# Scores, attention and messages in four units a row instead of 13 groups of four tiles

**Trace summary.** How to read it: one execution, slowest core, us unless ns; L and a number is a source line. 1 busy time by engine, 2 the same in 40 slices (tenths; PEclk the granted TensorE clock), 3 DMA queues, 4 the chain that set the end, 5 groups by cost and what they waited for, 6 DMA issues and landing times. The chain is left out here.

```text
span 6469.3 us, 252412 instructions
## 1 busy us (share of the span) xinstructions
PE 4315.1 (67%) x77257; PEld 3766.6 (58%) x77552; DVE 5422.2 (84%) x15996; ACT 2820.2 (44%) x10366; POOL 2093.7 (32%) x2033
## 2 busy tenths in 40 slices
PE   3566638996884887266665555556666666488887
PEld 3456537885884665255555444546666666377776
DVE  7999989996558888688888788878888888899887
ACT  0000007775884666165655555541111111277665
POOL 0355520003663666044444444433233323000000
PEclk6677769998997999666666655667777777699999
DMA  7500008995884999199999999987777777488886
GB/s 309 231 0 0 0 8 312 336 336 173 250 251 164 345 346 345 37 312 299 296 301 289 280 283 280 285 253 243 240 239 234 236 240 242 149 312 304 308 295 228
DMA packets 1198213, 1551.17 MB, mean 240 GB/s; under 512 B 372186, under 2 KB 701814, under 8 KB 1191720
## 3 DMA queue, kind: packets, MB, share of 16 engines
q1 hardware_dynamic: 1146408, 1496.07, 69.3%
q0 software_dynamic: 51584, 52.90, 2.5%
HBM read 903.11 MB, written 645.39 MB: 239 GB/s over the span
## 5 line engine op out<-in xcount | busy, mean ns | idle before, releaser
L723 POOL DMA_INDIRECT edge_rows<-p_ranked_rows,p_ranked_index x686 | 715.0, 1042 | 863.0 <-DMA p_ranked_rows<-in_edge_attr 657.3
L931 ACT CAST p_conv_counts<-p_conv_psA 128x512 bf16<-128x512 f32 x1274 | 732.8, 586 | 239.4 <-PE p_conv_psA L952 198.1
L1405 ACT ACTIVATE p_ranked_unused<-p_ranked_psR 128x128 bf16<-128x128 f32 x2548 | 674.1, 287 | 0.0
L964 PE MATMUL p_conv_acc<-table,p_conv_counts 128*128 128x192 bf16 x5096 | 633.6, 246 | 57.2 <-DVE sums L911 57.2
L131 DVE TENSOR_TENSOR p_conv_hot<-iota_twice,by_dst 128x512 bf16<-128x512 bf16 x1862 | 640.7, 415 | 7.9 <-PEq L104 4.5
L723 POOL DMA_INDIRECT edge_rows<-p_attend_rows,p_attend_index x338 | 345.1, 1021 | 788.5 <-DMA p_attend_rows<-in_edge_attr 694.7
L1567 ACT ACTIVATE p_attend_msg<-p_attend_logit 128x16 f32<-128x16 f32 x637 | 135.2, 216 | 1036.8 <-DVE p_attend_logit L1530 686.6
L1429 PE MATMUL p_ranked_psQK<-qm,p_ranked_sel 128*128 (+1 forms) x7644 | 482.0, 188 | 155.7 <-DMA p_ranked_hot<-kept_src 56.8
L952 PE MATMUL p_conv_psA<-p_conv_hot 128*128 128x128 bf16 x5096 | 550.8, 219 | 40.4 <-DMA p_conv_hot<-kept_dst 26.3
L1598 PE MATMUL p_attend_acc<-p_attend_msg,p_attend_hot_src 128*128 128x204 bf16 x2548 | 455.4, 317 | 177.9 <-DVE sums L1557 130.2
L1586 PE MATMUL p_attend_psV<-kv,p_attend_sel 128*128 128x64 bf16 x7644 | 436.9, 218 | 190.3 <-DVE p_attend_msg L1539 189.9
(11 more groups left out here) (290 smaller groups left out, 12474.1 us busy)
## 6 DMA issues: line engine op xcount, KB each, us to landing
kept_dst<-p_conv_hot SPq DMA_DIRECT2D x637, 256.0 KB, 2.3
kept_src<-p_layer_hot SPq DMA_DIRECT2D x637, 256.0 KB
p_ranked_nodes<-slot_rows SPq DMA_DIRECT2D x637, 256.0 KB, 5.6
kept_sel<-p_ranked_sel SPq DMA_DIRECT2D x637, 256.0 KB, 5.2
p_attend_sel<-kept_sel SPq DMA_DIRECT2D x637, 256.0 KB, 3.9
p_message_hot<-kept_dst SPq DMA_DIRECT2D x637, 256.0 KB, 5.5
p_conv_hot<-kept_dst SPq DMA_DIRECT2D x343, 256.0 KB
edge_rows<-sums SPq DMA_DIRECT2D x7, 11648.0 KB, 95.3
```

The costliest lines, as they stand in the source:

```text
L723: eng.indirect_dma_start(k.edge_rows, bass.IndirectOffsetOnAxis(self.index[b][:, t:t + 1], 0), self.rows[b][:, t, :], None, bounds_check=k ...
L931: eng.copy(flat(counts[counts_of[b]][:]), psA[bank_of[b]][:]).then_inc(copied, 1)
L964: last = eng.matmul(acc[:, 0:3 * width].rearrange("p (a n c) -> p a n c", a=1, n=3), counts[counts_of[b]][:, j, :], table[:, inner, :, 0:w ...
L1405: last = eng.activation(unused[:, three[b], t, :], psR[two[b]][:].rearrange("p (q s m) -> p q s m", s=P, m=2) [:, t // 2, :, t % 2], ACT.R ...
```

**Timings so far.**

| | before |
|---|---|
| median of three runs | 6469.55 us |
| the profiled execution, its span | 6471.33 us, 6469.3 us |
| busy: TensorE, VectorE, ScalarE, GpSimd | 67%, 84%, 44%, 32% of the span |
| mean granted TensorE clock | 0.782 |
| moved by DMA | 1551.17 MB, mean 240 GB/s |

**Task.**

```python
# layer 2: attention, 4 heads, keys of 8 and values of 16 (s = source, t = target of an edge)
compat = einsum('ehd,ehd->eh', q[s] * QK_SCALE * deg[s] ** -0.5, k[t])
ex     = exp(compat - segment_max(compat, s)[s])
attn   = ex / (segment_sum(ex, s)[s] + 1e-16)
out    = segment_sum(v[t] * attn[..., None], s)
# layer 3: messages
aggr   = segment_sum(relu(h[src] + edge_attr), dst)
out    = relu(relu((h + aggr) @ W1.T + b1) @ W2.T + b2) @ W3.T + b3
# layers 0 and 1: a two-step graph convolution; a message (h[row] * h[col]) @ W2.T + h[col] @ W1.T
```

**Change tried.** Three stages take a row in four units of 14, 12, 14 and 12 tiles. Each VectorE instruction covers a unit; only the ranks are still counted four tiles at a time, and the spread of the scores becomes three instructions. Buffers become fewer and longer, partly in tensors that lie free (`hidden`, `wide`). Lags are counted in units. Each half row has a PSUM bank of its own and is added to the sums on its own. The numbers of the two ends lie tile by tile in memory, so that a unit's are one contiguous stretch a partition; layer 1 stores the one-hots of the source alone.

```diff
+                        if keep_to is not None:
+                            eng.wait_ge(hot_ready, row * (2 * NB) + (2 * b + 2))
+                            eng.sem_inc(issuing, 1)
+                            eng.dma_start(keep_to[bass.ds(row, 1), :, b * BT * P:(b + 1) * BT * P]
+                                          .rearrange("a p c -> p (a c)"), hots[:, BT * P:]).then_inc(stored[b], 16)
...
+UNITS = ((0, 14), (14, 26), (26, 40), (40, SLOTS))
+NU = len(UNITS)
+LONGEST = max(end - first for first, end in UNITS)
+HALF = UNITS[2][0]
...
+    return row * NU + (NU + u + 1)
...
 def ranked_max_phase(nc, k, moved):
...
-        sel = [ph.sb(f"sel{i}", [P, 2, BT, P], BF16) for i in range(7)]
...
+        sel = [ph.sb(f"sel{i}", [P, LONGEST, 2, P], BF16) for i in range(2)]
...
+                    eng.dma_start(nodes[u % 2][:, 0:n * 2 * P],
+                                  k.slot_rows[bass.ds(row * SLOTS + first, n), :, :].rearrange("t w e -> (t w e)")
+                                  .unsqueeze(0).to_broadcast([P, n * 2 * P])).then_inc(nodes_in[u], 16)
...
+                def select(row, u):
+                    n = size(u)
+                    eng.wait_ge(nodes_in[u], row * 16 + 16)
+                    eng.wait_ge(gathered, by_unit(row, u - 2))
+                    eng.wait_ge(sel_kept[(u - 2) % NU], row * 16 + (32 if u >= 2 else 16))
+                    eng.tensor_scalar(sel[u % 2][:, 0:n, :, :].rearrange("p t w e -> p (t w e)"),
+                                      nodes[u % 2][:, 0:n * 2 * P], k.lane[:], None, ALU.is_equal)\
+                       .then_inc(sel_ready, 1)
...
-                staged(eng, (0, select), (2, score), (4, tops_of), (2, scatter))
+                staged(eng, (0, select), (1, score), (2, tops_of), (1, scatter), n=NU)
...
-                staged(eng, (3, scatter), (0, prefix), (0, gather))
...
+                staged(eng, (2, scatter), (0, gather), (0, prefix), n=NU)
...
 def attend_first_phase(nc, k, moved):
...
-                staged(eng, (0, lower), (2, message), (5, add_row))
+                staged(eng, (0, lower), (1, message), (3, add_half), n=NU)
...
-                staged(eng, (0, lower), (0, gather), (4, scatter))
+                staged(eng, (0, lower), (0, gather), (2, scatter), n=NU)
...
 def message_first_phase(nc, k):
...
+        msg = [ph.sb(f"msg{u}", [P, room], F32)[:] for u in range(2)] + \
+              [k.wide[:].rearrange("p c d -> p (c d)")[:, n * room:(n + 1) * room] for n in range(2)]
+        thirds = ph.sb("thirds", [P, D], F32)
+        psT = ph.ps("psT", [P, 2 * 1024], BF16)
+        psG = [ph.ps(f"psG{i}", [P, 1024], F32) for i in range(2)]
+        acc = [ph.ps(f"acc{i}", [P, 512], F32) for i in range(2)]
...
+                def add(row, u):
+                    n, half = size(u), u // 2
+                    at = UNITS[u][0] - half * HALF
+                    eng.wait_ge(gathered, by_unit(row, u))
+                    eng.wait_ge(made, by_unit(row, u - 2))
...
+                    eng.tensor_tensor(raw[u % 2][:, 0:n * D], psG[u % 2][:, 0:n * D], flat(edge[half][:, at:at + n, :]),
+                                      ALU.add).then_inc(added, 1)
+
+                def part_rests(row, u):
+
+                    eng.wait_ge(made, by_unit(row, u))
+                    eng.tensor_tensor(part(u, 1), part(u, 0), upper_halves(part(u, 0)), ALU.subtract)\
                        .then_inc(rest_made, 1)
...
+                    eng.tensor_tensor(upper_halves(part(u, 2)), part(u, 1), upper_halves(part(u, 1)), ALU.subtract)\
+                       .then_inc(parted, 1)
...
-                staged(eng, (0, add), (1, part_rests), (3, add_row))
...
+                staged(eng, (0, add), (1, part_rests), (3, add_half), n=NU)
...
-                staged(eng, (0, copy), (2, rectify))
...
+                staged(eng, (0, copy), (1, rectify), n=NU)
...
+                def turn(row, u):
+                    eng.wait_ge(copied, by_unit(row, u - 1))
...
+                def gather(row, u):
+                    eng.wait_ge(copied, by_unit(row, u))
+                    eng.wait_ge(added, by_unit(row, u - 2))
...
+                def scatter(row, u):
+                    half = u // 2
+                    eng.wait_ge(parted, by_unit(row, u))
...
-                staged(eng, (0, turn), (1, gather), (5, scatter))
+                staged(eng, (1, gather), (0, turn), (2, scatter), n=NU)
```

More of the change, by code:

```diff
@@ L735, in rows_phase @@
     with Phase(nc, "rows") as ph:
-        rows = ph.sb("rows", [P, 2, full + 1, P], BF16)
+        rows = ph.sb("rows", [P, full + 1, 2, P], BF16)
         psT = ph.ps("psT", [P, 2, 3 * 1024], BF16)
@@ L765, in _ @@
                 eng.wait_ge(copied, 4)
[L766 to L770, removed]
+                eng.dma_start(k.slot_rows[0:full * P, :, :].rearrange("(n p) w e -> p n (w e)", p=P),
+                              rows[:, 0:full, :, :].rearrange("p n w e -> p n (w e)")).then_inc(stored, 16)
+                eng.dma_start(k.slot_rows[full * P:MAIN, :, :].rearrange("p w e -> p (w e)"),
+                              rows[0:rest, full, :, :].rearrange("p w e -> p (w e)")).then_inc(stored, 16)
+                eng.wait_ge(stored, 32)
 def in_rounds(nc, k, first, later, final=None):
@@ L791, in done, with staged, steps @@
     return row * NB + (NB + b + 1)
-def staged(eng, *stages):
-    def steps(row, before, last=NB):
+def staged(eng, *stages, n=NB):
+    def steps(row, before, last=n):
         for b in range(last):
@@ L859, in sum_phase @@
         moving = Moving(ph, k, *moved) if moved is not None else None
-        stored = [ph.sem(f"stored{b}", 16) for b in range(NB)] if keep is not None else None
+        keeping = keep is not None or keep_to is not None
+        stored = [ph.sem(f"stored{b}", 16) for b in range(NB)] if keeping else None
         came = [ph.sem(f"came{b}") for b in range(NB)] if kept is not None else None
@@ L1231, in _, with by_unit, tiles_of, chunk_at @@
                 staged(eng, (1, turn), (2, gather), (5, scatter))
+UNITS = ((0, 14), (14, 26), (26, 40), (40, SLOTS))
+NU = len(UNITS)
+LONGEST = max(end - first for first, end in UNITS)
+HALF = UNITS[2][0]
+def by_unit(row, u):
+    return row * NU + (NU + u + 1)
+def tiles_of(u):
+    return range(UNITS[u][0], UNITS[u][1])
+def chunk_at(row, s):
+    return bass.ds(s, 1) if s < CH else bass.ds(row, 1)
+SUBS = [(u, a, min(a + BT, end)) for u, (first, end) in enumerate(UNITS) for a in range(first, end, BT)]
@@ L1234, in upper_halves, with by_sub @@
+NS = len(SUBS)
+assert NS % 2 == 0 and all(first % 2 == 0 for first, end in UNITS)
+def by_sub(row, n):
+    return row * NS + (NS + n + 1)
 def upper_halves(words):
-    return words.rearrange("p n t d -> p (n t d)").bitcast(BF16)
+    return words.bitcast(BF16).rearrange("p (e two) -> p e two", two=2)[:, :, 1]
 def ranked_max_phase(nc, k, moved):
-    (seven, back7), (four, back4), (three, back3), (two, back2) = (buffers(n) for n in (7, 4, 3, 2))
-    wide = RANKS * H
+    wide, qd = RANKS * H, H * DH
@@ L1252, in ranked_max_phase @@
[L1252 to L1258, removed]
+        hot = [ph.sb(f"hot{u}", [P, (b - a) // 2, P, 2], BF16) for u, (a, b) in enumerate(UNITS)]
@@ new lines, in ranked_max_phase @@
+        unused = [ph.sb(f"unused{i}", [P, BT, P], BF16) for i in range(2)]
+        rank_hot = [ph.sb(f"rank_hot{i}", [P, 3, LONGEST, RANKS], BF16) for i in range(2)]
+        spread = [ph.sb(f"spread{i}", [P, 3 * LONGEST, RANKS, H], BF16) for i in range(2)]
+        absent = [ph.sb(f"absent{i}", [P, LONGEST, RANKS], BF16) for i in range(2)]
+        scores = [ph.sb(f"scores{i}", [P, HALF * H], F32) for i in range(2)]
+        tops, top = ph.sb("tops", [P, NU, H], F32), ph.sb("top", [P, H], F32)
@@ L1259, in ranked_max_phase @@
+        psQK = [ph.ps(f"psQK{i}", [P, 1024], F32) for i in range(2)]
         psR = [ph.ps(f"psR{i}", [P, BT * P], F32) for i in range(2)]
         psX = [ph.ps(f"psX{i}", [P, 512], F32) for i in range(2)]
[L1261 to L1268, removed]
+        hot_in, nodes_in = ([ph.sem(f"{n}{u}") for u in range(NU)] for n in ("hot_in", "nodes_in"))
+        sel_kept = [ph.sem(f"sel_kept{u}", 16) for u in range(NU)]
@@ L1401, in read_ranks @@
-                def read_ranks(row, b):
-                    eng.wait_ge(prefixed, done(row, b))
-                    eng.wait_ge(rank_read, done(row, b - back3[b]))
-                    for t in range(BT):
-                        last = eng.activation(unused[:, three[b], t, :], psR[two[b]][:].rearrange("p (q s m) -> p q s m", s=P, m=2)
-                                              [:, t // 2, :, t % 2], ACT.Relu, bias=-OWN,
-                                              accum_out=rank[three[b]][:, t:t + 1])
-                    last.then_inc(ranked, 1)
@@ L1410, in copy_scores, with copy_query, read_ranks @@
-                def copy_scores(row, b):
-                    half = half_of(b)
-                    first, end = HALVES[half]
```

(153 more changed lines are left out.)

456 lines of the change are left out of this document (211 added, 245 removed).

**Outcome.** The kernel now needs 3.4% less time.

The kernel after takes 6255.36 us (median of four runs, 6252.57 to 6258.40) against 6472.08 us before on the same chip: a ratio of 0.9662, 95% interval 0.9644 to 0.9679, some 217 us less. The profiled execution has a span of 6255.5 us; 6385 us had been forecast, in a range from 6130 to 6680.

The account below looks back on a forecast made before the run. VectorE was taken as busiest in the four changed stages, with DMA queues close in layer 1 and the scores. 6470 - 615 + 545 = 6400 us, put at 6385 for shrinking row-end waits; range 6130 to 6680.

Parts of the forecast that it names:

- the sum of the gains: Layer 1, scores and attention: fewer, longer VectorE instructions and fewer stored bytes were to save 615 us together.
- the wait at the end of each row: Row ends: these waits were to shrink too, so 6385 us was predicted, a little below the sum of 6400.
- The loss: Messages: engines that alternate and a lower clock were to take about 1370 us, 545 us lost.
- 270 us forecast: Attention: five instructions a group saved nine times a row, 302 us, less about 30 for the second addition of sums.
- 290 us forecast: Scores: some 73 instructions a row go, 490 us by count, taken as 290 since durations overlap and bytes stay.
- 55 us forecast: Layer 1: half of the stored bytes go, and VectorE's 475 us of work then bound the stage, saving 55.
- a ring: Messages: scatter, parting, addition and gather wait for one another, so TensorE and VectorE alternate; 6.0 us a unit, 1175 us.
- 7.0 us a unit: Messages: about 7.0 us for a mean unit at a lower clock, instead of 6.0 at full clock, giving 1370 us.
- a clock of 0.62: Messages: with TensorE half idle, a lower clock was expected, as the 0.62 of the scores.
- Half clock throughout, the way to a slower kernel: Messages: half clock was to make 8.7 us a unit, 1705 us, and the kernel 6730 us; slower had chance 0.37.

**Why the prediction was half right.**

The direction was right and the range held the time, but the gain came out at 217 us where 87 had been forecast. The step that failed is the sum of the gains: 615 us forecast, 733.5 measured (34.5 in layer 1, 333.2 in the scores, 365.8 in attention). Its largest miss is attention, where the forecast put the wait at the end of each row at almost nothing. The loss was near, 545 us forecast and 518.3 measured, in part by luck. The main cause of the result is thus two large numbers that partly cancel. Longer instructions, longer transfers and a second bank, and in layer 1 half as many bytes to store, take 733 us out of three stages. In the fourth, the messages, an order of steps that makes TensorE and VectorE wait for each other in turn, and the lower clock of TensorE that comes with it, put most of 518 us back: with that order swapped 346 us of them went.

**Attention: 270 us forecast, 365.8 measured.** The forecast counted the instructions that go, and that was good: VectorE's busy time fell by 257.5 us. What the sum left out is the wait at the end of a row, for which it took only 15 us off the total of all stages. With one bank a row, TensorE waited until VectorE had read the sums, 2.7 us a row on average and 3.8 at most, and VectorE then ran dry; its idle time fell by 108.3 us with a bank for each half. With the second bank taken away alone, attention rose by 134 us, from 876.1 to 1010.1. The wait could be read before the change: 48 waits of TensorE for the sums, 130 us.

The Trainium skill (VectorE: DVE Perf Modes, the section on the TRN2 errata) has a float32 addition of N elements take (N + 151) / 0.96 ns. This case's trace agrees at the lengths of the units: by that rule 957 and 1091 ns for 768 and 896 elements, and 958 and 1092 measured; for 256 elements it gives 424, and 417 were measured.

**Scores: 290 us forecast, 333.2 measured, for another reason.** The forecast called VectorE the busiest engine, took the bytes as unchanged and put the gain down to fewer instructions. VectorE's work did fall by 324.5 us, but the queues, at 0.91 of the stage before against 0.82 for VectorE, were the fuller of the two. With the units kept and only the transfers cut to four tiles again, the scores took 1543.5 us: the shorter program with such transfers gives 83 us of the 333. With node numbers that arrive in one transfer but in gapped stretches of 1 KB, and the rest cut, they took 1499.1, so 128 us, although there 98 selections were slower. The other 205 to 250 us come with the transfers: 768 to 896 KB at a time instead of 256 for the node numbers and the stored one-hots, and the same 466 MB went at 370 GB/s instead of 291. The Trainium skill advises this (DMA: Bandwidth & Descriptors, the sections on bandwidth and on rules for kernel authors): join small transfers, to 1 MiB and more. This trace agrees in direction, with 291 GB/s and 370. After the change the queues still hold the stage up, but not by much: with 84 MB less to store it took 1226.0 us, 68 less, and then VectorE waited 112 us for ScalarE's ranks.

**Layer 1: 55 us forecast, 34.5 measured.** VectorE's waits for the stored one-hots went from 47.0 to 18.4 us; the forecast had taken VectorE's own work as the only limit left. No run took this apart.

**Messages: 545 us lost forecast, 518.3 measured.** The forecast read a ring off the order of the steps: TensorE scatters unit u-2 ahead of gathering u, VectorE adds u-1 ahead of parting u-2, so gather, addition, parting and scatter follow one another. The trace shows that ring, and VectorE waits 683 us in it for gathers. With the parting put ahead of the addition, and the rectifying ahead of the copy, and nothing else changed, the stage fell from 1353.6 to 1007.7 us; with the 13 groups of before it took 846.9, and the whole kernel 5741.93 us. So 172 us of the 518 remain with the order swapped (1007.7 us against 835.3 before); the gathers then waited 258 us for ScalarE's copies, and why so much is left stays open.

The size was partly luck. The forecast gave 7.0 us a unit, and it took 6.9. At full clock it had 6.0; two turns that ran with TensorE at its faster pace took 5.87 and 5.38 us, so 5.6. It then named a clock of 0.62, as the scores had had, and by that its 2.7 us of TensorE work would have made 7.7 us a unit, some 1500 us, and a kernel slower than before; the 7.0 that it took lies between the two and is not worked out. The clock granted was 0.81. By an estimate from these turns, 6.8 us on average against 5.6, the lower clock costs some 230 us of the stage. Half clock throughout, the way to a slower kernel, did not happen.

**What to carry to other kernels.**

When instructions are made longer and buffers fewer, write down for every engine which step stands ahead of which: a lag of one long unit is not the lag of five short groups, and two engines that each do "new work first" can lock into a ring that costs more than the instructions saved. Read the granted clock of such a stage too, as here the ring and a lower clock of TensorE came and went together. For a stage near its queues' limit, ask what the change does to the size and the number of transfers, not only to the bytes. And count the waits at the end of a row with their own row of the trace: here they were worth a third of attention's gain.

**What the runs showed of the hardware that was not expected.**

- The number of transfers seems to matter beside the size of packets. With all three transfers of the scores cut there were 396152 packets on SyncE's queue and 309 GB/s; with the gapped node numbers there were 462309 packets in fewer transfers, and 318 GB/s. Whether the queues or SyncE's issuing bears this stays open: SyncE waited 507 us for selections after the change and under 5 us with all three cut, where it only issued, yet the queues were at 0.96 of their time there. Issuing from a second engine was not tried.
- The same selection with gaps in its input took 2079 ns for 3584 elements in one buffer (1186 without gaps), and 1040 ns for 3072 in the other (1044 without). The two differ in the buffer and also in the number of stretches, seven against six; which of them slowed the one was not tried.
- TensorE at work for 63% of the messages was granted 0.81 of its clock, and 36 gathering matmuls there took 1.83 us at one time and 1.21 us at another, 13 us later; in the swapped order the mean was 0.95.
